# Weights handed over transposed, and their product accumulated in eight banks as its chunks arrive

**Profiler page.** The page is one execution under the profiler, slowest core; times in us unless marked ns, Lnnn a source line. Parts: engine busy times, 40 slices in busy tenths (PEclk is TensorE's granted clock), DMA queues, the critical chain, the costliest instruction groups (busy, mean ns, idle before and its releaser), DMA issues.

```text
span 1234.5 us, 16974 instructions; the slowest of 8 cores (1229.9 to 1234.5 us)
## 1 busy us (share of the span) xinstructions
PE 1215.0 (98%) x5822; PEld 557.9 (45%) x5822; DVE 701.2 (57%) x1239; ACT 273.4 (22%) x499; POOL 177.8 (14%) x125
## 2 busy tenths in 40 slices
PE   7999999999999999999999999999999999999998
PEld 4454444444444444444444444444444444444443
DVE  4458460878787775454544545455454554645553
ACT  3453333122122221121111211212112112121120
POOL 2332124666662100000000000000000000000000
PEclk9999999999999999999999999999999999999999
DMA  9899674476664544242442424424254342533433
GB/s 137 201 245 232 148 149 139 165 218 220 215 225 144 146 93 112 43 120 61 111 111 61 120 53 118 111 60 120 44 128 99 73 119 44 128 83 88 112 81 90
DMA packets 202324, 153.21 MB, mean 124 GB/s; under 512 B 170984, under 2 KB 173056, under 8 KB 201216
## 3 DMA queue, kind: packets, MB, share of 16 engines
q1 hardware_dynamic: 195424, 135.32, 43.3%
q0 software_dynamic: 5456, 8.39, 4.6%
q10 hardware_dynamic: 1360, 8.41, 1.9%
HBM read 76.60 MB, written 41.94 MB: 96 GB/s over the span
## 4 chain that ended last, share of the span: by engine, by line
PE 91%; DMA 4%; DVE 4%; issue 1%; POOL 0%; SPq 0%; ACT 0%; DVEq 0%; POOLq 0%; ACTq 0%
PE ring L1109 36%; PE po L1156 18%; PE pf L1156 13%; PE pf L927 4%; PE po L927 4%; PE ring L945 4%; PE ring L1036 2%; DMA y<-x 2%; DVE T L580 1%; PE po L1064 1%; PE pf L1070 1%; DMA T<-x 1%; PE po L1057 1%; PE po L997 1%; PE pf L945 1%; DMA V<-W 1%
## 5 line engine op out<-in xcount | busy, mean ns | idle before, releaser
L1109 PE MATMUL ring<-XT,gq 128*128 128x512 bf16 x2048 | 452.5, 379 | 0.0
L632 DVE TENSOR_REDUCE mx<-ring 128x1 f32<-128x512 f32 x256 | 176.2, 690 | 239.6 <-PE ring L1109 239.4
L1109 PEld LDWEIGHTS ring<-XT,gq 128*128 128x128 bf16 x2048 | 200.4, 98 | 241.6
L892 ACT ACTIVATE Et<-ring,ngm 128x1024 bf16<-128x1024 f32 x128 | 141.5, 1110 | 629.6 <-DVE ngm L645 618.7
L1156 PE MATMUL po<-T,PT 128*128 128x512 bf16 x512 | 119.7, 383 | 2.1 <-DVE PT L681 2.1
L1156 PE MATMUL pf<-V,PT 128*128 128x512 bf16 x512 | 115.7, 379 | 0.0
L1156 PE MATMUL po<-V,PT 128*128 128x512 bf16 x512 | 115.6, 379 | 0.0
L945 PE MATMUL ring<-XT,T 128*128 128x512 bf16 x448 | 101.4, 379 | 0.0
L1156 PEld LDWEIGHTS po<-T,PT 128*128 128x128 bf16 x512 | 50.5, 99 | 64.0 <-issue 4.7
L1156 PEld LDWEIGHTS po<-V,PT 128*128 128x128 bf16 x512 | 50.1, 98 | 60.4
L1156 PEld LDWEIGHTS pf<-V,PT 128*128 128x128 bf16 x512 | 50.1, 98 | 60.4
(11 more groups left out here) (129 smaller groups left out, 1008.6 us busy)
## 6 DMA issues: line engine op xcount, KB each, us to landing
T<-x SPq DMA_DIRECT2D x30, 512.0 KB, 5.4
y<-y_scratch SPq DMA_DIRECT2D x30, 512.0 KB, 4.6
out<-y SPq DMA_DIRECT2D x30, 512.0 KB, 3.8
y<-x SPq DMA_DIRECT2D x26, 512.0 KB, 5.3
y_scratch<-y SPq DMA_DIRECT2D x18, 512.0 KB, 3.8
gq<-q_scratch SPq DMA_DIRECT2D x32, 256.0 KB, 3.1
q_scratch<-PT ACTq DMA_DIRECT2D x7, 1024.0 KB, 7.9
y_scratch<-T SPq DMA_DIRECT2D x14, 512.0 KB, 3.5
```

Of the source, the lines that this page charges most:

```text
L632: e.reduce_max(mx8[:, b:b + 1], bank[b % 4], axis=AX.X).then_inc(s_smx, 1)
L892: e.activation(Et[:, a:a + 1024], ring[:, 1024 * v:1024 * (v + 1)], AF.Exp, bias=ngm[:, h:h + 1], scale=SCALE, accum_out=r4[:, t % 2, 2 * ...
L1109: mm = e.matmul(bank[b], gq[:, t % 2, c, :], XT[:, c, tb * 512:(tb + 1) * 512], start=(c == 0), stop=(c == 7))
```

**Old kernel.**

| | before |
|---|---|
| time, median of 3 runs | 1236.96 us (1236.33 to 1237.33) |
| the profiled execution: its own time, and the span of its slowest core | 1236.01 us, 1234.5 us |
| TensorE busy in the span | 1215.0 us (98%) |
| VectorE, ScalarE, GpSimd busy | 701.2, 273.4, 177.8 us |
| TensorE idle in 0 to 10, 10 to 60 us | 8.70, 0.91 us |
| TensorE idle in 60 to 200, 200 to 400, 400 to 1234 us | 0, 2.63, 6.70 us |
| mean granted TensorE clock | 0.998 to 1.0 on all cores |

**Task.**

```python
xn = layernorm(x)
Q, K, V = xn @ W1 + b1, xn @ W2 + b2, xn @ W3 + b3
attn = softmax(Q @ K.T / 32)
a = (attn @ V) @ W4 + b4
W_real = einsum('abcd,cefg->abefdg', G1_R, G2_R).reshape(512, 512)   # G1: 1,32,4,32; G2: 4,16,1,16
W_imag = einsum('abcd,cefg->abefdg', G1_I, G2_I).reshape(512, 512)
xr, xi = split(xn, 2, axis=-1)
f = concat([xr @ W_real.T - xi @ W_imag.T, xr @ W_imag.T + xi @ W_real.T], -1) + bias
out = x + a + f
```

**Change tried.** W1, W2 and W3 are handed over transposed, b1 to b3 by partition, and G1 and G2 already spread over 128 partitions, so they are loaded where they were turned or spread before. All turns of W3 and W2 on TensorE, the DMA transposes of W1 and the float32 products for G and the biases are gone. W3's and W4's left half come in five chunks each, in alternation, and W4's right half in four. W34 is accumulated in eight PSUM banks at once, with the sum over j outside. ScalarE evicts the even banks and VectorE the odd ones. The bias row comes behind tile 2. Twelve of the 28 operations for the complex weights stand before the first evictions, and x is asked for when the fourth and fifth chunk of W4 have landed.

```diff
 def sync_program(e):
-        for ri, g1 in enumerate((g1r_d, g1i_d)):
-            e.dma_start(g1n[ri], bass.AP(g1.tensor, 0, [[32, 128], [1, 32]])).then_inc(d_g1[ri], 16)
-        e.wait_ge(d_w4b, 16)
+        for ri, (g1, g2) in enumerate(((g1r_d, g2r_d), (g1i_d, g2i_d))):
+            e.dma_start(g1x[ri].rearrange("p q b c -> p q (b c)"),
+                        g1.rearrange("p (q n) -> p q n", q=4)).then_inc(d_g, 16)
+            e.dma_start(g2x[ri].rearrange("p c e -> p (c e)"), g2).then_inc(d_g, 16)
         for k in range(4):
+            e.wait_ge(d_w4a[3 + k // 2], 16)
             e.dma_start(xg[k], x_d[rows(k), :]).then_inc(d_xg[k], 16)
...
-            if k in (11, 13, 15, 17):
...
 def gpsimd_program(e):
+        for c, (k0, n) in enumerate(wchunk):
+            load_rows(W3T, w3_d, k0, n, d_w3t[c])
+            load_rows(W4half[0], w4_d[:, 0:512], k0, n, d_w4a[c])
+        for c in range(4):
+            load_rows(W4half[1], w4_d[:, 512:1024], 2 * c, 2, d_w4b[c])
...
 def vector_program(e):
+        for n in range(12):
+            weight_op(n)
+        for m in (1, 3, 5, 7):
+            evict_w34(m, 0)
+        for n in range(12, 15):
+            weight_op(n)
         stats(0)
         stats(1)
         shift(0)
+        evict_w34(1, 1)
+        evict_w34(3, 1)
         stats(2)
         shift(1)
+        evict_w34(5, 1)
+        evict_w34(7, 1)
         evict_group(("xn", 0))
...
 def scalar_program(e):
+        for m in (0, 2, 4, 6):
+            evict_w34(m, 0)
         ln_rstd(0)
+        evict_w34(0, 1)
+        evict_w34(2, 1)
         ln_rstd(1)
+        evict_w34(4, 1)
+        evict_w34(6, 1)
         ln_rstd(2)
...
 def tensor_program(e):
-        turn(("w3", 0))
-        turn(("w3", 1))
...
+        def fold34(h):
+            for j in range(6):
...
+                for m in range(8):
+                    e.matmul(fbank[m], W3T[:, j, rows(m)], W4half[h][:, j, :],
+                             start=(j == 0), stop=False)
...
+            for m in range(8):
+                for j in (6, 7):
+                    mm = e.matmul(fbank[m], W3T[:, j, rows(m)], W4half[h][:, j, :],
+                                  start=False, stop=(j == 7))
+                mm.then_inc(s_w34m, 1)
+        fold34(0)
+        fold34(1)
+        turn(("xn", 0))
+        turn(("xn", 1))
```

More of the change, by code:

```diff
@@ L36, in build_nc @@
     x_d = nc.dram_tensor("x", [T, D], F32, kind="ExternalInput").ap()
[L37 to L42, removed]
+    w1_d = nc.dram_tensor("W1T", [D, D], F32, kind="ExternalInput").ap()
+    w2_d = nc.dram_tensor("W2T", [D, D], F32, kind="ExternalInput").ap()
+    w3_d = nc.dram_tensor("W3T", [D, D], F32, kind="ExternalInput").ap()
     w4_d = nc.dram_tensor("W4", [D, D], F32, kind="ExternalInput").ap()
+    b1_d = nc.dram_tensor("b1", [128, 8], F32, kind="ExternalInput").ap()
+    b2_d = nc.dram_tensor("b2", [128, 8], F32, kind="ExternalInput").ap()
+    b3_d = nc.dram_tensor("b3", [128, 8], F32, kind="ExternalInput").ap()
     b4_d = nc.dram_tensor("b4", [D], F32, kind="ExternalInput").ap()
[L45 to L48, removed]
+    g1r_d = nc.dram_tensor("G1R", [128, 512], F32, kind="ExternalInput").ap()
+    g2r_d = nc.dram_tensor("G2R", [128, 64], F32, kind="ExternalInput").ap()
+    g1i_d = nc.dram_tensor("G1I", [128, 512], F32, kind="ExternalInput").ap()
+    g2i_d = nc.dram_tensor("G2I", [128, 64], F32, kind="ExternalInput").ap()
     br_d = nc.dram_tensor("brl", [512], F32, kind="ExternalInput").ap()
@@ L118, in build_nc @@
     bias_in = y[:, 1, :]
-    W3raw = V[:, 8:16, :]
+    W3T = V[:, 8:16, :]
     W4raw = V[:, 16:24, :]
-    W2raw = V[:, 24:32, :]
     W2T = XT[:, :, 3072:4096]
-    W1raw = A
     W1T = V[:, 24:32, :]
-    W3T = XT[:, :, 3072:4096]
     W4half = [W4raw[:, :, 0:512], W4raw[:, :, 512:1024]]
@@ L134, in build_nc @@
     aflat = A.rearrange("p a n -> p (a n)").bitcast(F32)
[L135 to L138, removed]
     g1x = [Wf[:, :, 1024 + 256 * ri:1280 + 256 * ri].bitcast(F32)
@@ L143, in build_nc @@
            for ri in range(2)]
[L144 to L147, removed]
+    bcol = aflat[:, 0:24]
     gtf = gtflat.bitcast(F32)
@@ L165, in build_nc @@
     b21, b22 = V[:, 16:32, 0:512], V[:, 16:32, 512:1024]
[L167 to L171, removed]
+    fbank = [bank[0], bank[1], obank[2], obank[3], obank[0], obank[1], bank[2], bank[3]]
     def sem(name):
         return E(nc.semaphore(name))
-    s_gtp, s_w3tp, s_w34m = sem("gtp"), sem("w3tp"), sem("w34m")
-    s_xtp, s_vmm, s_w2tp = sem("xtp"), sem("vmm"), sem("w2tp")
+    s_w34m, s_xtp, s_vmm, s_cbm = sem("w34m"), sem("xtp"), sem("vmm"), sem("cbm")
     s_cm, s_am, s_ubm = sem("cm"), sem("am"), sem("ubm")
@@ L182, in build_nc @@
     s_pt = [sem("pt0"), sem("pt1")]
-    s_idf, s_g1e, s_rep, s_cbe = sem("idf"), sem("g1e"), sem("rep"), sem("cbe")
+    s_rep, s_cbe, s_cbv = sem("rep"), sem("cbe"), sem("cbv")
     s_wdv = sem("wdv")
@@ L195, in build_nc @@
     s_ye, s_yf, s_yh = sem("ye"), sem("yf"), sem("yh")
-    s_g2e, s_g1x, s_g2x = sem("g2e"), sem("g1x"), sem("g2x")
-    s_ln, s_rstd, s_w34e = sem("ln"), sem("rstd"), sem("w34e")
+    s_ln, s_rstd = sem("ln"), sem("rstd")
+    s_wea, s_wed = sem("wea"), sem("wed")
     s_vev, s_ae, s_gev, s_exp, s_f = sem("vev"), sem("ae"), sem("gev"), sem("exp"), sem("f")
@@ L202, in build_nc @@
     s_xs, s_t1, s_t4 = sem("xs"), sem("t1"), sem("t4")
-    d_g1 = [sem("d_g1r"), sem("d_g1i")]
-    d_g2, d_bb, d_bc = sem("d_g2"), sem("d_bb"), sem("d_bc")
-    d_w1t = [sem(f"d_w1t{k}") for k in range(4)]
[L207 to L211, removed]
+    d_g, d_bb, d_bc = sem("d_g"), sem("d_bb"), sem("d_bc")
+    d_w3t = [sem(f"d_w3t{k}") for k in range(5)]
+    d_w4a = [sem(f"d_w4a{k}") for k in range(5)]
+    d_w4b = [sem(f"d_w4b{k}") for k in range(4)]
+    d_w2t = [sem(f"d_w2t{k}") for k in range(4)]
+    d_w1t = [sem(f"d_w1t{k}") for k in range(4)]
     d_xg = [sem(f"d_xg{k}") for k in range(4)]
@@ L220, in build_nc @@
     d_out = [sem("d_out0"), sem("d_out1")]
+    wchunk = [(0, 1), (1, 1), (2, 2), (4, 2), (6, 2)]
     def step_groups(k):
[L222 to L226, removed]
+        return [("xn", k + 2)] if k + 2 < NPE else []
+    groups = [("xn", 0), ("xn", 1)] + [g for k in range(NT) for g in step_groups(k)]
     seq = {g: q for q, g in enumerate(groups)}
@@ L249, in sync_program @@
     def sync_program(e):
-        for ri, g1 in enumerate((g1r_d, g1i_d)):
-            e.dma_start(g1n[ri], bass.AP(g1.tensor, 0, [[32, 128], [1, 32]])
-                        ).then_inc(d_g1[ri], 16)
-        e.wait_ge(d_w4b, 16)
+        for ri, (g1, g2) in enumerate(((g1r_d, g2r_d), (g1i_d, g2i_d))):
+            e.dma_start(g1x[ri].rearrange("p q b c -> p q (b c)"),
+                        g1.rearrange("p (q n) -> p q n", q=4)).then_inc(d_g, 16)
+            e.dma_start(g2x[ri].rearrange("p c e -> p (c e)"), g2).then_inc(d_g, 16)
         for k in range(4):
+            e.wait_ge(d_w4a[3 + k // 2], 16)
             e.dma_start(xg[k], x_d[rows(k), :]).then_inc(d_xg[k], 16)
@@ L392, in gpsimd_program, with load_rows @@
     def gpsimd_program(e):
-        def load_pair(dst, src, k, done):
-            e.dma_start(dst[:, 2 * k:2 * k + 2, :],
-                        src[256 * k:256 * (k + 1), :]
+        def load_rows(dst, src, k0, n, done):
+            e.dma_start(dst[:, k0:k0 + n, :], src[128 * k0:128 * (k0 + n), :]
                         .rearrange("(c p) n -> p c n", p=128)).then_inc(done, 16)
-        def load_row(m):
-            e.dma_start(W3raw[:, m, :], w3_d[rows(m), :]).then_inc(d_w3[m], 16)
-        load_row(0)
+        for c, (k0, n) in enumerate(wchunk):
[3 more added lines that the diff above has]
+            load_rows(W4half[1], w4_d[:, 512:1024], 2 * c, 2, d_w4b[c])
         e.memset(ident[:, :], 0.0).then_inc(s_id, 1)
@@ L406, in gpsimd_program @@
                         pattern=[[-1, 128]], channel_multiplier=1).then_inc(s_id, 1)
[L407 to L414, removed]
         e.wait_ge(d_xg[1], 16)
-        load_pair(W2raw, w2_d, 0, d_w2[0])
-        load_pair(W2raw, w2_d, 1, d_w2[1])
+        load_rows(W2T, w2_d, 0, 2, d_w2t[0])
+        load_rows(W2T, w2_d, 2, 2, d_w2t[1])
         def ln_apply(k):
@@ L431, in gpsimd_program @@
             if k in (1, 2):
-                load_pair(W2raw, w2_d, k + 1, d_w2[k + 1])
+                load_rows(W2T, w2_d, 2 * k + 2, 2, d_w2t[k + 1])
             elif k in (4, 5, 6, 7):
[L434 to L437, removed]
+                load_rows(W1T, w1_d, 2 * k - 8, 2, d_w1t[k - 4])
         e.wait_ge(s_wdv, 28)
@@ L479, in evict_group @@
                 return
-            e.wait_ge({"w3": s_w3tp, "xn": s_xtp, "w2": s_w2tp}[kind], n + 1)
-            dst = {"w3": W3T, "xn": XT, "w2": W2T}[kind]
-            e.tensor_copy(dst[:, :, rows(n)], pt[0]).then_inc(s_pt[0], 1)
+            e.wait_ge(s_xtp, n + 1)
+            e.tensor_copy(XT[:, :, rows(n)], pt[0]).then_inc(s_pt[0], 1)
         def step(k):
@@ L511, in weight_op, with evict_w34 @@
```

(205 more changed lines are left out.)

**Estimate beforehand.** TensorE was taken to bound the kernel; V starting at about 47.5 us saves 3 us, plus 3.6 for W2's turns, minus 3.5 for the bias row, plus a little for fewer DMA transposes: 3.5 us, giving 1233.5 us, range 1228.5 to 1238.5.

**After the run.** The kernel needs nearly the same time, 0.22% more.

The changed kernel is slower: 1.0022 times the time of the kernel before, 95% interval 1.0015 to 1.0030. In some runs of every kernel the cores of a die show a lower granted clock and take longer; the ratios leave these runs out and the medians do not, so a ratio is not quite the quotient of two medians.

The account below looks back on a forecast made before the run.

Parts of the forecast that it names:

- The first step: From 18.90 us to the first V tile at 50.48 us TensorE runs unbroken; what precedes that tile moves the end equally.
- the last chunk of W3 and of W4's left half would land at 27 to 29 us: Head of the kernel: all eight banks need these chunks; estimated about 27.5 us at 0.29 MB per us, with x competing.
- 80 products of 0.216 us follow without a break: After the last W3 and W4 chunk: 16 and then 64 products for W34 on TensorE, 17.3 us.
- the tail of about 2 us from the last product to the first V tile: Before V: the second half's eight banks finish in the last 3.5 us; evictions share VectorE and ScalarE with layer norm.
- The balance of the rest: After the first V tile starts: 3.6 us gained for W2's turns, 3.5 us taken off for the later bias row.
- The strongest way to the other side: x delays the last weight chunk 5 us more, first layer norms stall behind evictions: V at about 53 us, 1240 us.
- the smallest of the three chances: Chances for the whole kernel's time: faster 0.55, the same 0.29, slower 0.16.

**Why the prediction was wrong.**

The forecast was 1233.5 us, 3.5 us faster by its own sum, in a range up to 1238.5; it came out at 1239.56, 0.22% slower. The main cause is the order of instructions on VectorE and ScalarE at the seam between the last products for W34 = W3 W4 and the first V tile (a tile of normalized x times W34): the layer norms of tiles 1 and 2 stand behind evictions that have to wait for the last products of W34. Moved ahead of these evictions, and nothing else changed, they leave a kernel of 1234.36 us, 0.9984 times the kernel before where the change gave 1.0022.

- The first step was that TensorE bounds the stretch and that what comes before the first V tile moves the end by as much. The second half of this held: the last V product starts 3.0 us later in the mean of the cores, and the spans end 2.8 us later. The first half held of the kernel before; in the changed one TensorE was busy for 7.7 us less but idled more in the first 110 us: 16.7 us in place of 9.2 us (8.7 and 0.5) for weights, and 3.5 us for layer norms.
- That the last chunk of W3 and of W4's left half would land at 27 to 29 us was right: 27.5 us on the slowest core.
- That behind it 80 products of 0.216 us follow without a break was the first step that failed. On the slowest core the second half waited 0.46 us and then 1.75 us for chunks of W4's right half, so the products ended at 47.3 us, not at 45. (The profile puts the 0.46 us down to ScalarE, but the eviction needed had ended 1.5 us earlier.) On four other cores it also waited, for 0.27 to 1.28 us, for VectorE to evict the first half from the same banks. With x asked for only after the last chunk of W4, the waits for weights went, but one of up to 2.93 us for VectorE's evictions came, the products ended at 47.5 us in the mean of the cores as against 47.3, and the kernel took 1238.71 us, 1.0020 times the kernel before.
- The term that decided was the tail of about 2 us from the last product to the first V tile. It was taken from the evictions' own durations; that they share two in-order queues with the layer norm was seen, but not followed instruction by instruction. It measured 5.6 us (47.3 to 52.9 us on the slowest core): 2.0 us for three turns of x on TensorE, and waits of 2.18 and 1.37 us for GpSimd to scale tiles 1 and 2, for which the sum had nothing. VectorE had stood idle for 5.33 us in front of the eviction with tile 2's statistics queued behind it. With the layer norms of tiles 1 and 2 put ahead of these evictions, the tail took 2.7 to 2.9 us on the eight cores.
- No term stood for the clock. With the two waits the granted clock fell to 0.50 on the slowest core, and the first V tile took 4.2 to 6.1 us on six of the eight cores in place of 3.6. With products of no use in the two waits it took 3.62 us everywhere, and the kernel 1236.69 us, 1.0009 times the kernel before in place of 1.0022. So the clock is about half of the loss: 1.6 of 2.7 us by these ratios, whose intervals overlap a little, and 1.3 of 3.0 us by the V tiles in the trace. It follows from the waits, so the order is behind this half too. The Trainium skill's page "TensorE: Matmul & The Clock Gate", section "Wait — 56ns, not 53.3ns?", gives 426.7 ns from start to start of a 512-column product at 1.2 GHz and 215.7 ns at 2.4 GHz. The trace agrees: sixteen products take 3.45 us at the higher level, 0.216 us each, and in the first V tile of the slowest core, at granted clock 0.50, every second product starts at 53.76, 54.61 and 55.47 us, 0.43 us for each.
- The balance of the rest was right: 3.6 us less for the turns of W2 against 3.5 us for the bias row that comes later. The first V tile is 1.7 us late in the mean of the cores and the last 3.0 us; the difference of 1.3 us is what the first V tile took longer at the lower clock (4.9 us in the mean in place of 3.6). From the last V tile to the end nothing differs (1018.3 and 1018.1 us).
- The strongest way to the other side was named with nearly the right numbers (V at 53 us, 1240 us), and slower had the smallest of the three chances, 0.16. Of its two halves, the layer norms stalled behind evictions is what happened; the last early weight chunk, delayed by x for 5 us more, is not, so that its numbers came so close is in part luck.
- Putting the complex-weight sums back to the tiles where they had stood left the kernel at 1239.68 us (1.0027 times the kernel before, in place of 1.0022), so the early sums cost and gave nothing here.

What is open: with the layer norms moved ahead, the first V tile starts at 51.1 us, as before the change, and the last V product 0.3 us earlier, in the one profiled execution; the measured gain is about 2 us (0.05 to 0.26%). A part of this is the execution that was profiled: it took 1235.89 us, where the median is 1234.36, and its products for W34 ended at 48.4 us in the mean of the cores, 1.1 us later than in the changed kernel's, though nothing that they need had been moved. Where the rest comes from the trace doesn't show. Nor was a kernel tried in which neither x nor the sums hold up the second half of W34.

**What to carry to other kernels.**

When products of many banks end together, the evictions all fall due at the end, and whatever stands behind them in an engine's queue falls due after that. Follow the first instruction of the next stage through every in-order queue that it shares with such evictions, and put what has its inputs already in front of what must wait: here that order alone was worth 4.7 us (0.9984 in place of 1.0022). Waits of TensorE can also cost the clock behind them: those of 2.18 and 1.37 us did on six of eight cores, 1.3 us in the mean, and the one of 1.18 us that was left with the order mended did on none. So a wait is to be counted with the slower products that may follow it.

**What the runs showed of the hardware.**

The clock's answer to the same wait varies between the cores of one execution. All eight cores had waits of 2.18 and 1.35 to 1.37 us, split by a turn of eight transposes; the first V tile took its 3.6 us on two of them and 4.2 to 6.1 us on six. The two were cores 0 and 1; with x asked for after the last chunk of W4, and nearly the same waits, they were cores 1 and 2.

At the start of the trace, the row of the granted clock is no guide. In the changed kernel these products come 0.43 us apart, the lower level's pace, while the stretch's row says 1.00:

```profile
10.49 1.06 PE L918 MATMUL pf<-V 128*128 128x512 bf16 x2
11.35 1.06 PE L918 MATMUL po<-V 128*128 128x512 bf16 x2
```

```profile
8.00:12.00 4.00, 2.31 (x6) 0.87 (x7) 1.75 (x3) 0.00 (x0) 3.46 (x7) 1.00 1.05 174
```

ScalarE's table load moves with its first activation. Before, it was at 7.4 us:

```profile
7.39 1.28 ACT L847 ACT_TABLE_LOAD   x1 [7.39 <-DMA T<-G2I]
```

The change left ScalarE nothing to do until the first eviction, so the load came in front of that one, at the seam between the halves of W34:

```profile
28.22 1.28 ACT L802 ACT_TABLE_LOAD   x1 [28.22 <-PE ring L927]
29.51 0.60 ACT L802 ACTIVATE T<-ring 128x512 bf16<-128x512 f32 x1
```

The eviction ended at 30.1 us all the same, before TensorE came back to its bank at 31.6 us, so no cost of this load shows on this core.
